# Attention pooling over 200 behaviours per user: two transfers of x are issued ahead of the mask transfers

**Profiler page.** The page is one execution under the profiler, slowest core; times in us unless marked ns, Lnnn a source line. Parts: engine busy times, 40 slices in busy tenths (PEclk is TensorE's granted clock), DMA queues, the critical chain, the costliest instruction groups (busy, mean ns, idle before and its releaser), DMA issues.

```text
span 231.2 us, 3881 instructions; the slowest of 8 cores (211.1 to 231.2 us)
## 1 busy us (share of the span) xinstructions
PE 190.6 (82%) x1144; PEld 103.4 (45%) x1144; DVE 130.3 (56%) x603; ACT 142.8 (62%) x386; POOL 110.9 (48%) x139
## 2 busy tenths in 40 slices
PE   0893999999999995991999559969992999999824
PEld 0561445554555553541455234534651555555311
DVE  5336066401189687142880940658558049996796
ACT  2272476778776866782377166734853677787590
POOL 7872255556564753561255505523752355440850
PEclk9998599999999999999799968988999799999975
DMA  6999999797968798579689969996994985649000
GB/s 112 302 136 408 290 326 342 258 290 85 121 123 130 128 339 265 64 135 250 150 142 190 361 176 111 120 346 56 151 353 68 198 347 103 189 74 229 4 0 23
DMA packets 9476, 43.30 MB, mean 187 GB/s; under 512 B 832, under 2 KB 2240, under 8 KB 7488
## 3 DMA queue, kind: packets, MB, share of 16 engines
q1 hardware_dynamic: 9456, 43.07, 76.7%
HBM read 42.01 MB, written 1.05 MB: 186 GB/s over the span
## 4 chain that ended last, share of the span: by engine, by line
DMA 40%; PE 33%; DVE 18%; issue 2%; ACT 2%; SPq 2%; POOL 1%; ACTq 0%; POOLq 0%; DVEq 0%
DMA far_weights<-attn 21%; PE bank L486 18%; DMA far_wide<-far_weights 12%; PE bank L519 10%; DMA xs<-in_xT 7%; DVE xs L463 5%; DVE xs L454 5%; PE bank L502 3%; PE bank L541 2%; DVE attn L429 2%; DVE part L440 1%; POOL valid_i L291 1%; DVE parts L445 1%; SPq L247 1%; ACT t L339 1%
## 5 line engine op out<-in xcount | busy, mean ns | idle before, releaser
L486 PE MATMUL bank<-xs,wx 128*80 128x200 f32 x512 | 114.3, 359 | 22.9 <-ACT t L339 12.0
L339 ACT ACTIVATE t<-bank,bias 80x200 f32<-80x200 f32 x256 | 92.6, 419 | 56.4 <-PE bank L486 47.6
L486 PEld LDWEIGHTS bank<-xs,wx 128*80 128x80 f32 x512 | 74.0, 159 | 68.3 <-issue 54.4
L309 POOL TENSOR_TENSOR wx<-wx_raw,w_xbc 128x320 f32<-128x320 f32 x63 | 55.4, 879 | 101.4 <-PE bank L486 101.1
L463 DVE SCALAR_TENSOR_TENSOR xs<-xs,far_wide 128x200 f32<-128x200 f32 x128 | 49.5, 444 | 24.2 <-DMA far_wide<-far_weights 24.2
L519 PE MATMUL bank<-t,later_sb 128*64 128x400 f32 x256 | 60.0, 548 | 0.0
L299 POOL TENSOR_TENSOR wx_raw<-early_sb 128x320 f32<-128x320 f32 x63 | 47.0, 746 | 0.8 <-DMA early_sb<-in_early 0.8
L362 ACT ACTIVATE t<-bank,bias 128x400 f32<-128x400 f32 x64 | 37.9, 592 | 9.9 <-PE bank L519 7.0
L454 DVE SCALAR_TENSOR_TENSOR xs<-xs,bank 128x200 f32<-128x200 f32 x112 | 34.4, 358 | 5.5 <-PE bank L502 5.2
L410 DVE SCALAR_TENSOR_TENSOR scored<-bank,shift,valid 128x200 f32<-128x200 f32 x16 | 6.8, 423 | 47.3 <-PE bank L541 47.3
L502 PE MATMUL bank<-parts,user_sel 128*128 128x200 bf16 x112 | 20.2, 274 | 14.6 <-DVE xs L454 7.3
(11 more groups left out here) (33 smaller groups left out, 47.1 us busy)
## 6 DMA issues: line engine op xcount, KB each, us to landing
xs<-in_xT SPq DMA_DIRECT2D x15, 1600.0 KB, 15.8
far_wide<-far_weights SPq DMA_DIRECT2D x9, 1600.0 KB, 13.5
xs<-in_xT SPq DMA_DIRECT2D x4, 400.0 KB, 7.8
far_weights<-attn SPq DMA_DIRECT2D x9, 100.0 KB, 13.9
valid_i<-in_masks SPq DMA_DIRECT2D x4, 150.0 KB
early_sb<-in_early SPq DMA_DIRECT2D x1, 288.0 KB, 3.4
later_sb<-in_later SPq DMA_DIRECT2D x1, 138.5 KB, 6.0
out<-pooled_sb SPq DMA_DIRECT2D x1, 120.0 KB, 1.7
```

Of the source, the lines that this page charges most:

```text
L309: nc.gpsimd.tensor_tensor(wx[:, i % WBUF, :, :], wx_raw[:, i % 2, :, :], w_xbc[:, :].rearrange("p (a h) -> p a h", a=1).broadcast_to([128, ...
L339: last = nc.scalar.activation(t1[0:H1, i % 2, at:at + L], z1_ps[n][0:H1, m * L:(m + 1) * L], ACT.Tanh, bias=bias1[:, u:u + 1], scale=0.5)
L486: last = nc.tensor.matmul(z1_ps[n][0:H1, m * L:(m + 1) * L], wx[:, i % WBUF, u % CHUNK, :], xs[:, (u // GROUP) % XBUF, u % GROUP, :], star ...
```

**Old kernel.**

| what | before |
|---|---|
| device time, median of 3 | 225.56 us (224.52 to 227.96) |
| span of the profiled execution, slowest core | 231.2 us |
| spans of the 8 cores in it | 211.1 to 231.2 us |
| busy share PE / ACT / DVE / POOL | 82 / 62 / 56 / 48% |
| mean granted TensorE clock, slowest core | 0.930 |
| chain that ended last: DMA / PE / DVE | 40 / 33 / 18% |
| median from issue to landing, 1.6 MB of x / 0.4 MB of x | 15.8 / 7.8 us |

**Computes.**

```python
q = broadcast(queries, (B, L, 128))            # B = 2048 users, L = 200
feats = concatenate([q, x, q - x, q * x], -1)  # x = user_behaviors (B, L, 128)
h = sigmoid(feats @ w1 + b1)                   # 80 wide
h = sigmoid(h @ w2 + b2)                       # 40 wide
scores = h @ w3 + b3
scores = where(masks != 0, scores, -2**32 + 1)
attn = softmax(scores, axis=1)
return sum(attn * x, axis=1)
```

**Patch.** SyncE's program issues groups 1 and 2 of x before it waits for the cleared mask tile and issues the four mask transfers. Groups 3 to 6 follow the masks as they did.

```diff
+            def load_x(g):
+                sp.dma_start(xs[:, g % XBUF, :, :]...,  xT[g, :, :]).then_inc(x_in[g % XBUF], 16)
+
+            load_x(1)
+            load_x(2)
             sp.wait_ge(zeroed, 1)
             for c in range(QUADS):
                 sp.dma_start(valid_i[QUAD * c:QUAD * c + ROWS, :, :].rearrange("p g l -> p (g l)"),
                              masks[c, :, :]).then_inc(in_mask, 16)
-
-            def load_x(g):
-                sp.dma_start(xs[:, g % XBUF, :, :]...,  xT[g, :, :]).then_inc(x_in[g % XBUF], 16)
-
-            for g in range(1, XBUF):
+            for g in range(3, XBUF):
                 load_x(g)
```

More of the change, by code:

```diff
@@ L243, in _ @@
                              xT[0, :, c * CHUNK * L:(c + 1) * CHUNK * L]).then_inc(x_first[c], 16)
+            def load_x(g):
+                sp.dma_start(xs[:, g % XBUF, :, :].rearrange("d u l -> d (u l)"), xT[g, :, :]).then_inc(x_in[g % XBUF], 16)
+            load_x(1)
+            load_x(2)
             sp.wait_ge(zeroed, 1)
@@ L248, in _ @@
                              masks[c, :, :]).then_inc(in_mask, 16)
-            def load_x(g):
-                sp.dma_start(xs[:, g % XBUF, :, :].rearrange("d u l -> d (u l)"), xT[g, :, :]).then_inc(x_in[g % XBUF], 16)
-            for g in range(1, XBUF):
+            for g in range(3, XBUF):
                 load_x(g)
```

**After the run.** Slower: a run takes 2.5% more time than it did.

The changed kernel took 231.65 us, median of 4 runs (229.62 to 235.22), beside 225.28 us before (224.52 to 227.96): a ratio of 1.0251, 95% interval 1.0164 to 1.0338. It is slower; whether by more than 2%, this interval leaves open. Ratios, and mean spans over the cores, are of undisturbed runs, since a disturbed one, in which the cores of a die show a lower clock, is several us longer with any kernel; medians are of all runs.

The account below looks back on a forecast made before the run. Two transfers were taken to bound the start: group 1 of x for TensorE, the masks for VectorE. A 2.4 us later widening plus about 1 us of half clock gave 225.6 + 3.4 = 229.0 us, lowered to 228.5 us, range 222 to 233.

Parts of the forecast that it names:

- a change within 2% as the likeliest outcome: Whole kernel time: chance 0.52 of staying within 2%, against 0.33 slower and 0.15 faster by over 2%.
- Group 1 of x lands before TensorE asks for it: At the start: group 1 lands near 17 us, removing TensorE's 3.98 us pause and the half clock's roughly 3 us.
- The masks move back by 9.0 us: At the start: masks follow 3.2 MB of x at 357 GB/s, landing near 27.7 us instead of 18.7 us.
- 4.0 us for `valid` and `penalty`: On VectorE after the masks land: making valid and penalty takes 2.20 + 1.83 us.
- 5.0 us from the first scores to the widening: Before group 0's first widening: 5.0 us from first score operation, putting it at 36.7 us, 2.4 us later than before.
- The half clock costs another microsecond or so: On TensorE after the longer pause at the first widening: the half clock falls behind 34 us, costing another 1 us or so.
- Most of it reaches the end: After the start: TensorE is busy nearly without a break, so most of the delay reaches the end, 225.6 + 3.4 us.
- later waits for far weights: Later in the kernel: these waits may swallow some of the delay, so 228.5 us instead of the 229.0 us sum.
- The rival: At the start: masks overtake x, land by 21 us, time 219.5 us; faster by over 2% was given 0.15.

**Why the prediction had the direction right and the size too small.**

The prediction was 228.5 us (222 to 233), about 1.3% over before, with a change within 2% as the likeliest outcome. Measured were 231.65 us and a ratio of 1.0251 (1.0164 to 1.0338) and, in a second set of runs, 232.6 us and 1.0325 (1.024 to 1.041). The times lie in the range, and both miss the centre on the same side: 2.9 us more were forecast, and the medians rose by 6.4 and 5.0 us.

**Main cause of the outcome.** The masks of all groups are needed before the first group can be weighted. With two groups of x ahead of them in SyncE's queue they arrive at 29.0 us instead of 18.8 us (mean of 8 cores). VectorE, which had 6.61 us to spare on the slowest core, becomes the one waited for; ScalarE waits for it, and TensorE for ScalarE. Group 3 is scored 5.0 us later, and the cores end later by about as much (mean span 223.7 us against 217.3 us). Two runs isolate it. With the order and the bytes of the change kept and VectorE's wait for the masks left out, the ratio fell from 1.0325 to 1.0017 (0.9878 to 1.0155), and the mean span from 6.4 us above the kernel before to 0.4 us above it. With six groups ahead of the masks instead of two, the masks came at 47.5 us, group 3 was scored 23.0 us later than before, and the mean span of the cores grew by 24.1 us, the time by a ratio of 1.1106 (1.1004 to 1.1207).

**Step by step.**

- *Group 1 of x lands before TensorE asks for it, its pause and the half clock behind it go, and TensorE could be at the first widening, which spreads the weights of group 0 over the partitions, near 27 us.* Right: no pause for group 1, a granted clock of 1.00 from 22 to 28 us where it was 0.50, and, with the wait for the masks left out, a first widening at 27.5 us.
- *The masks move back by 9.0 us, the 3.2 MB at 357 GB/s.* Short by about a microsecond: 10.2 us on the mean of the cores (29.0 less 18.8), with the masks in at 29.1 us when it was measured again.
- *4.0 us for `valid` and `penalty`, which VectorE makes from the masks, and 5.0 us from the first scores to the widening, hence 36.7 us.* The place was right, 36.9 us on the mean of the cores, by two errors that cancel: VectorE's part took 7.9 us and not 9.0 us. It was then compared with the 34.35 us of the slowest core; the mean core before was at 33.5 us. So the slip was 3.5 us, not 2.4 us. This is a mis-sized term: one core's row stood for eight that differ by 4 us there (30.9 to 35.2 us).
- *The half clock costs another microsecond or so behind the new pause.* Right in kind, and short: from the first widening to the scoring of group 3 the slip grows from 3.5 to 5.0 us, by 1.5 us. The pause was 7.4 us on the slowest core, and the clock of 35 to 41 us was 0.65.
- *Most of it reaches the end, and later waits for far weights, which go out to HBM and come back, may swallow some.* Of the slip of 5.0 us at group 3, 3.8 us were left at group 4, where the first far weights have been used: two cores of the kernel before took 16.2 and 16.5 us from the one to the other, and all the others, before and after, about 12.0 us. But at the end nothing was missing: the mean span grew by 6.4 us in the second set (5.3 us with every run counted), and by 24.1 us (23.0 us) where group 3 was 23.0 us late. So taking 0.5 us off the sum was a step the wrong way. What makes up behind group 4 for the part that was lost no run isolates.
- *The rival: the masks overtake x and land by 21 us, and the time is 219.5 us.* It did not happen in one queue. Put in a queue of their own the masks did land at 19.1 us, with TensorE waiting for x again and the first widening at 32.3 us; the time was 232.2 us beside 229.4 us. Even with no wait for the masks at all, and group 3 scored 5.9 us early, nothing was gained. So the price of the rival was wrong as well: it took a lead at the start for a gain at the end.

**Why a slip counts and a lead does not.** The weights of the first far group go out and back through the queue that carries x. The traces show what happens there. With no wait for the masks, their store of 100 KB was issued at 38.0 us (mean of the cores) and landed by 51.6 us, behind loads of x; in the kernel before, issued at 43.9 us, by 52.3 us. A lead of 5.9 us shrank to 0.7 us there, and to 1.2 us at the scoring of group 4. In the change that store is issued at 48.9 us and landed by 56.1 us, 7.2 us after, not much less than the 8.4 us of before, so 3.8 of the 5.0 us pass on. No run gives this store a queue of its own, so this account is read from waits and not tested. What stays open besides is the exact size, and the delay by itself: no run made the masks as late in the old order as they are in the change. Delaying VectorE alone, in the old order, until group 2 of x was in, moved group 3 by only 1.9 us, the mean span by 2.4 us, and the time by a ratio of 1.0019 (0.9966 to 1.0072). And the new order without the wait for the masks leaves up to 1.5% to the order itself.

**What to carry to other kernels.**

Transfers of one queue land nearly in the order of issue (the next section has the numbers), so issue them in the order of need. Before a large transfer is put ahead of a small one, ask what the small one gates, how long its consumer idles now (6.6 us here) and how long the large one takes (10.2 us here). Then follow a slip and a lead to the end separately: in this kernel a slip ran through, while a lead lasted only to the next transfer that still had to wait in the same queue. Read a start on all the cores: in a kernel whose cores end 20 us apart, the slowest core's row is one sample, and one profiled execution can be a long one.

**What the runs showed of the hardware.**

- Transfers in one queue kept their order closely enough that 1.6 MB of x ahead cost the masks 5.3 us, 3.2 MB 10.2 us and 9.6 MB 28.6 us, on the mean of the cores. The section "Queues, rings and completion order" of the Trainium skill's page "DMA: Bandwidth & Descriptors" has each DMA engine take descriptors in the order of its ring; these delays agree with it.
- The masks are slow for their size. With six groups of x ahead of them, the stretch from 40 to 47 us, just before they were in, moved 80 GB/s at a DMA share of 0.42, 0.56 MB in all and so about the masks' 0.6 MB; in the change the stretch from 22 to 28 us, just before they were in, moved 134 GB/s at a share of 0.95, where stretches in which x streams move 295 to 413 GB/s. Their rows go to partitions 0 to 11 of each 32. By the section "Door 1: The DMA port swizzle" of the Trainium skill's page "SBUF — State Buffer" those reach 6 of the 16 ports, at about 27 GB/s each: an estimate of 163 GB/s from that page, which the stretches do not exceed. No run here varies the partitions, so the cause is only argued.
- A second queue did shorten the delay of a small transfer: 19.1 us instead of 29.0 us, at the price of a new 2.89 us wait for x on the slowest core.
- The spans of the eight cores, which all do the same work, differ by 11 to 20 us in one profiled execution (217.0 to 227.8 us after, 211.1 to 231.2 us before), and the median of the kernel before moved from 225.3 to 229.4 us from one set of runs to another. Differences of 1% were not to be had from four runs.
